# Two GAT layers of a graph network: attention terms and segment maxima kept as node columns, own weights spread by DMA

### Which function is being tuned?

```python
def gat_layer(x, W, a_s, a_d, b, src, dst):
    h = (x @ W).reshape(-1, H, C)
    al_src = jnp.einsum('nhc,hc->nh', h, a_s)
    al_dst = jnp.einsum('nhc,hc->nh', h, a_d)
    e = jax.nn.leaky_relu(al_src[src] + al_dst[dst], NEG_SLOPE)   # slope 0.2
    m = jax.ops.segment_max(e, dst, num_segments=N)
    w = jnp.exp(e - m[dst])
    denom = jax.ops.segment_sum(w, dst, num_segments=N)
    alpha = w / jnp.maximum(denom[dst], 1e-16)
    out = jax.ops.segment_sum(h[src] * alpha[:, :, None], dst, num_segments=N)
    return out.reshape(-1, H * C) + b
# src, dst hold each node's loop to itself as well
x = relu(gat_layer(x, W1, a_src1, a_dst1, b1, src, dst))
x = relu(gat_layer(x, W2, a_src2, a_dst2, b2, src, dst))
```

### What was edited?

The source and target terms are computed by 25 products that give each tile's 8 sums as columns (nodes on the partitions), from `H` as the stationary side and a 128x8 `selectors`. Low row, high row and own logit are worked out on columns of 128x100. Two transposes turn them to rows of 100x128, which go to HBM in one transfer for each kind; the own weight gets its Exp on the columns, is turned as well, and four transfers spread it from HBM over the 32 partitions of each head. `load_rows(1)` and that spreading stand behind tile 1 of the first sweep in SyncE's queue. In the diff some declarations are left out.

```diff
@@ -189,8 +189,8 @@
         table_d = nc.dram_tensor("message_table", [TYPES * NP, D], F32).ap()
-        rows_d = nc.dram_tensor("logit_rows", [2 * HEADS, NP], F32).ap()
-        parts_d = nc.dram_tensor("logit_row_parts", [3, 2 * NP], BF16).ap()
+        rows_d = nc.dram_tensor("logit_rows", [3 * HEADS, NT * TP], F32).ap()
+        parts_d = nc.dram_tensor("logit_row_parts", [3, 2 * NT * TP], BF16).ap()
         rec_d = nc.dram_tensor("sorted_edges", [TP * NCH, 2], I32).ap()
...
@@ -240,7 +243,6 @@
         hp = [tiles[:, 3 * NP + s * 256:3 * NP + (s + 1) * 256].rearrange("p (g n) -> p g n", g=2) for s in range(3)]
-        smaxD = tiles[0:TP, 0:NT * D]
         den = sb("attention_sum", [128, AW])
@@ -249,8 +251,12 @@
         parts = [rows[0:3, s, 1, 0, :].bitcast(BF16).rearrange("p (h n) -> p h n", h=2) for s in range(2)]
-        row_whole, row_rest = sb("row_whole", [TP, RW]), sb("row_rest", [TP, RW])
-        row_parts = sb("row_parts", [TP, 3, RW], BF16)
+        turned_rows = den[0:HEADS * NT, 0:3 * TP].rearrange("p (k n) -> p k n", k=3)
+        row_rest = den[0:2 * NT, 3 * TP:4 * TP]
+        row_parts = den[0:2 * NT, 4 * TP:4 * TP + 3 * TP // 2].bitcast(BF16).rearrange("p (k n) -> p k n", k=3)
+
+        def by_head(a):
+            return a.rearrange("p (h t) -> p h t", h=HEADS)
@@ -444,23 +450,21 @@
-                def out(k, h, a):
-                    sp.dma_start(rows_d[k * HEADS + h:k * HEADS + h + 1, :], a[HC * h:HC * h + 1, :]).then_inc(S("rows_out"), 16)
-                sp.wait_ge(S("low_row"), layer + 1)
+                sp.wait_ge(S("rows_turned"), layer + 1)
+                sp.dma_start(rows_d[0:2 * HEADS, :].rearrange("(k h) (t p) -> (h t) k p", h=HEADS, p=TP),
+                             turned_rows[:, 0:2, :]).then_inc(S("rows_out"), 16)
+                sp.wait_ge(S("row_split"), layer + 1)
+                sp.dma_start(parts_d.rearrange("k (c p) -> c k p", p=TP), row_parts).then_inc(S("parts_out"), 16)
+                sp.wait_ge(S("self_turned"), layer + 1)
+                sp.dma_start(rows_d[2 * HEADS:, :].rearrange("h (t p) -> (h t) p", p=TP), turned_rows[:, 2, :]).then_inc(S("self_out"), 16)
+                sp.wait_ge(S("rows_out"), 16 * (layer + 1))
+                sp.wait_ge(S("parts_out"), 16 * (layer + 1))
+                load_rows(0)
+
+            def own_weights(layer):
+                sp.wait_ge(S("self_out"), 16 * (layer + 1))
                 for h in range(HEADS):
-                    out(1, h, P2)
-                sp.wait_ge(S("rows_out"), 16 * (2 * HEADS * layer + HEADS))
-                sp.dma_start(row_whole[:, :], rows_d[HEADS:HEADS + 2, :].rearrange("h (p c) -> (h p) c", c=RW)).then_inc(S("row_back"), 16)
-                sp.wait_ge(S("high_row"), layer + 1)
-                for h in range(HEADS):
-                    out(0, h, Df if h < 2 else P1)
-                sp.wait_ge(S("row_split"), layer + 1)
-                sp.dma_start(parts_d.rearrange("k (p c) -> p k c", c=RW), row_parts[:, :, :]).then_inc(S("parts_out"), 16)
-                sp.wait_ge(S("rows_out"), 16 * 2 * HEADS * (layer + 1))
-                sp.wait_ge(S("parts_out"), 16 * (layer + 1))
-                sp.wait_ge(S("gat_rows"), layer + 1)
-                load_rows(0)
-                load_rows(1)
+                    sp.dma_start(P3[HC * h:HC * h + HC, :], rows_d[2 * HEADS + h:2 * HEADS + h + 1, 0:NP].to_broadcast([HC, NP])).then_inc(S("self_in"), 16)
@@ -478,6 +482,9 @@
                         sp.dma_start(B[c % 2][0:n, :], count_m[cols_of(t), q * AW:(q + 1) * AW]).then_inc(S(f"block_in{c % 2}"), 16)
+                        if isinstance(t, int) and t == 1 and q == 0:
+                            load_rows(1)
+                            own_weights(layer)
                         if isinstance(t, int) and t == 0 and 0 < q < AQ - 1:
...
@@ -763,10 +771,14 @@
                     product([(W, P1)], [("attended", CH)], "gat_h")
-                product([(asel, H)], [("gat_sel", layer + 1)], "gat_s", ("gat_h_copied", CH * layer))
-                product([(adel, H)], [], "gat_d", ("gat_s_copied", CH * layer))
-                to_node_major(Sf, [("gat_d_copied", CH * (layer + 1))])
-                to_node_major(H, [("s_cols", layer + 1)])
+                pe.wait_ge(S("gat_sel"), layer + 1)
+                pe.wait_ge(S("gat_h_copied"), CH * (layer + 1))
+                for t in range(NT):
+                    n = rows_of(t)
+                    last = mm(SM[0:n, 2 * HEADS * t:2 * HEADS * (t + 1)], H[:, t * TP:t * TP + n], selectors[:, :])
+                last.then_inc(S("columns_summed"), 1)
+                to_node_major(H, [])
+                pe.wait_ge(S("s_cols"), layer + 1)
                 if layer == 0:
@@ -798,12 +810,13 @@
                     last.then_inc(S("seg_turned"), 1)
-                pe.wait_ge(S("smax_spread"), layer + 1)
-                for t in range(NT):
-                    n = rows_of(t)
-                    last = nc.tensor.transpose(BIG[:, t // 4, (t % 4) * TP:(t % 4) * TP + n],
-                                               smaxD[0:n, t * D:(t + 1) * D], ident[0:n, 0:n])
-                last.then_inc(S("smax_turned"), 1)
+                pe.wait_ge(S("columns_made"), layer + 1)
+                for k in range(2):
+                    last = nc.tensor.transpose(SM[0:HEADS * NT, k * TP:(k + 1) * TP], logit[k][:, :], ident)
+                last.then_inc(S("rows_made"), 1)
+                pe.wait_ge(S("rows_turned"), layer + 1)
+                pe.wait_ge(S("self_weight"), layer + 1)
+                nc.tensor.transpose(SM[0:HEADS * NT, 2 * TP:3 * TP], logit[2][:, :], ident).then_inc(S("self_made"), 1)
@@ -830,7 +843,7 @@
-                pe.wait_ge(S("gat_rows"), layer + 1)
+                pe.wait_ge(S("self_turned"), layer + 1)
                 for h in range(2):
@@ -1009,12 +1022,10 @@
             for layer in range(2):
-                for a, made, copied in ((H, "gat_h", "gat_h_copied"), (Sf, "gat_s", "gat_s_copied"),
-                                        (Df, "gat_d", "gat_d_copied")):
-                    for b in range(CH):
-                        act.wait_ge(S(made), CH * layer + b + 1)
-                        A_(chunk(a, b), big[:, b, :], ACT.Copy).then_inc(S(copied), 1)
-                copy_nm(others=1)
+                for b in range(CH):
+                    act.wait_ge(S("gat_h"), CH * layer + b + 1)
+                    A_(chunk(H, b), big[:, b, :], ACT.Copy).then_inc(S("gat_h_copied"), 1)
+                copy_nm()
                 if layer == 0:
@@ -1069,8 +1080,11 @@
-                act.wait_ge(S("self_logit"), layer + 1)
-                A_(P3, P3, ACT.Exp).then_inc(S("self_weight"), 1)
+                act.wait_ge(S("rows_made"), layer + 1)
+                A_(turned_rows[:, 0:2, :], SM[0:HEADS * NT, 0:2 * TP].rearrange("p (k n) -> p k n", k=2), ACT.Copy).then_inc(S("rows_turned"), 1)
+                A_(logit[2][:, :], logit[2][:, :], ACT.Exp).then_inc(S("self_weight"), 1)
+                act.wait_ge(S("self_made"), layer + 1)
+                A_(turned_rows[:, 2, :], SM[0:HEADS * NT, 2 * TP:3 * TP], ACT.Copy).then_inc(S("self_turned"), 1)
@@ -1385,17 +1399,22 @@
             for layer in range(2):
-                o(v.tensor_scalar(asel, block_m, col("as1" if layer == 0 else "as2"), None, ALU.mult))
-                o(v.tensor_scalar(adel, block_m, col("ad1" if layer == 0 else "ad2"), None, ALU.mult))
+                for k, name in enumerate(("as", "ad")):
+                    o(v.tensor_scalar(selectors[:, k * HEADS:(k + 1) * HEADS], block_m[:, 0:D:HC], col(f"{name}{layer + 1}"), None, ALU.mult))
                 signal("gat_sel")
-                dve.wait_ge(S("turned"), 2 * layer + 1)
+                dve.wait_ge(S("columns_summed"), layer + 1)
+                sums = SM[:, 0:2 * HEADS * NT].rearrange("p (t k) -> p t k", k=2 * HEADS)
                 for n, t in ((TP, slice(0, NT - 1)), (TL, slice(NT - 1, NT))):
-                    o(v.tensor_copy(s1[0:n, :].rearrange("p (t h) -> p t h", h=HEADS)[:, t, :],
-                                    bigT[0:n, t, :].rearrange("p t (h c) -> p t h c", c=HC)[:, :, :, 0]))
+                    o(v.tensor_copy(s1[0:n, :].rearrange("p (t h) -> p t h", h=HEADS)[:, t, :], sums[0:n, t, 0:HEADS]))
+                    o(v.tensor_copy(d1[0:n, :].rearrange("p (h t) -> p t h", h=HEADS)[:, t, :], sums[0:n, t, HEADS:2 * HEADS]))
                 o(v.tensor_scalar(s8[:, :], s1[:, :], 0.8, None, ALU.mult))
...
                 signal("s_cols")
+                s_by_head = s1[:, :].rearrange("p (t h) -> p h t", h=HEADS)
+                o(v.tensor_copy(logit[0][:, 0:2 * NT], d1[:, 0:2 * NT]))
+                o(v.tensor_tensor(by_head(logit[2][:, :]), s_by_head, by_head(d1[:, :]), ALU.add))
+                o(v.scalar_tensor_tensor(logit[2][:, :], logit[2][:, :], 0.2, logit[2][:, :], ALU.mult, ALU.max))
                 if layer == 0:
@@ -1430,39 +1449,28 @@
```

(41 more changed lines are left out.)

### Where does the old version spend its time?

One profiled execution on the slowest core, in us unless ns is written; L12 is line 12 of the kernel. 1 busy time (PEld: TensorE's weight loads), 2 busy tenths in 40 slices (PEclk: granted clock), 3 DMA queues, 4 the chain that ended last, 5 costly groups with the idle time before them and its releaser, 6 DMA issues.

```text
span 6281.2 us, 55011 instructions
## 1 busy us (share of the span) xinstructions
PE 3186.6 (51%) x14943; PEld 1713.3 (27%) x14944; DVE 3178.6 (51%) x4163; ACT 1780.2 (28%) x2554; POOL 3820.7 (61%) x2602
## 2 busy tenths in 40 slices
PE   1311111111113657778333677699999944444444
PEld 0211111111111222222333122144444423333333
DVE  4355555444446998998698899812100151111111
ACT  0100000000002437887443698810011151000001
POOL 0377777777777888888787899700000007777774
PEclk6555555555556777887655799999999975555555
DMA  9412121221226953333696333377776642222222
GB/s 410 124 0 0 0 1 0 1 1 0 1 1 222 349 183 103 99 97 73 227 312 220 95 104 100 77 272 261 250 249 232 239 148 71 52 52 52 52 52 41
DMA packets 445126, 757.42 MB, mean 121 GB/s; under 512 B 274047, under 2 KB 351465, under 8 KB 405477
## 3 DMA queue, kind: packets, MB, share of 16 engines
q1 hardware_dynamic: 275056, 698.96, 32.7%
q0 software_dynamic: 163840, 54.71, 9.3%
q10 hardware_dynamic: 6146, 2.68, 0.2%
HBM read 549.51 MB, written 187.36 MB: 117 GB/s over the span
## 4 chain that ended last, share of the span: by engine, by line
PE 23%; issue 21%; POOL 17%; DVE 15%; DMA 14%; ACT 3%; POOLq 1%; SPq 1%; DVEq 0%; ACTq 0%
PE PS L628 19%; POOL edge_weight_and_count L571 12%; POOL tiles L602 6%; DVE tiles L1486 5%; DMA edge_weight_and_count<-weight_and_count,target 5%; DVE feature_major L1421 4%; DMA tiles<-edge_weight_and_count 4%; DMA copies_then_records<-edge_count 3%; DVE tiles L1479 3%; DMA tiles<-message_table,gather_index 2%; PE PS L748 1%; PE PS L932 1%; PE PS L814 1%; DMA message_table<-tiles 1%; ACT copies_then_records L1059 1%
## 5 line engine op out<-in xcount | busy, mean ns | idle before, releaser
L591 POOL DMA_INDIRECT sorted_edges<-record_slot,place_slot x784 | 1581.0, 2017 | 295.9 <-issue 214.0
L571 POOL DMA_INDIRECT edge_weight_and_count<-weight_and_count,target x784 | 1240.8, 1583 | 687.5 <-issue 250.6
L602 POOL DMA_INDIRECT tiles<-message_table,gather_index x808 | 774.4, 958 | 1390.6 <-DMA message_table<-tiles 1144.6
L628 PE MATMUL PS<-tiles 128*64 128x392 f32 (+1 forms) x3200 | 726.1, 581 | 259.7 <-DVE tiles L1486 252.6
L628 PE MATMUL PS<-tiles,node_major 128*128 128x448 f32 (+1 forms) x2100 | 810.7, 547 | 11.1 <-ACT node_major L988 10.7
L932 PE MATMUL PS<-tiles 128*128 128x128 f32 x1616 | 491.8, 460 | 613.3 <-DMA tiles<-message_table,gather_index 613.3
L1486 DVE SCALAR_TENSOR_TENSOR tiles<-tiles,copies_then_records 128x1568 f32<-128x1568 f32 (+1 forms) x400 | 701.7, 1784 | 91.4 <-ACT tiles L1090 73.2
L1421 DVE SCALAR_TENSOR_TENSOR feature_major<-tiles,s,feature_major 128x1600 f32<-128x1600 f32 (+3 forms) x384 | 679.3, 1845 | 47.2 <-ACT tiles L1046 47.1
L932 PEld LDWEIGHTS PS<-tiles 128*128 128x128 f32 x1616 | 374.7, 322 | 730.9 <-issue 730.9
L1633 DVE TENSOR_TENSOR tiles<-lane_row,edges 128x1024 f32<-128x1024 f32 x101 | 123.6, 1226 | 880.4 <-PE PS L932 870.9
L628 PEld LDWEIGHTS PS<-tiles,node_major 128*128 128x128 f32 (+1 forms) x2100 | 400.8, 193 | 398.4 <-issue 382.3
(11 more groups left out here) (241 smaller groups left out, 3740.0 us busy)
## 6 DMA issues: line engine op xcount, KB each, us to landing
tiles<-edge_weight_turned SPq DMA_DIRECT2D x72, 1568.0 KB, 7.2
tiles<-edge_count SPq DMA_DIRECT2D x72, 1568.0 KB, 7.2
tiles<-edge_weight_and_count SPq DMA_DIRECT2D x48, 1600.0 KB, 9.0
edge_weight_and_count<-tiles SPq DMA_DIRECT2D x48, 1568.0 KB, 39.4
copies_then_records<-edge_count SPq DMA_DIRECT2D x192, 392.0 KB, 3.2
tiles<-edge_weight_and_count SPq DMA_DIRECT2D x48, 1536.0 KB
edge_weight_turned<-copies_then_records SPq DMA_DIRECT2D x48, 768.0 KB, 4.8
edge_count<-copies_then_records SPq DMA_DIRECT2D x24, 800.0 KB, 4.4
```

The source lines that it names most:

```text
L571: nc.gpsimd.indirect_dma_start(out=edge_d, out_offset=bass.IndirectOffsetOnAxis(ap=idx[:, s, a:a + 1], axis=0), in_=pay[:, s, a, :], in_of ...
L591: nc.gpsimd.indirect_dma_start(out=rec_d, out_offset=bass.IndirectOffsetOnAxis(ap=place_slot[:, s, a:a + 1], axis=0), in_=rec_slot[:, s, a ...
L602: nc.gpsimd.indirect_dma_start(out=msg[:, s, a, :], out_offset=None, in_=table_d, in_offset=bass.IndirectOffsetOnAxis(ap=gs[:, s, a:a + 1] ...
L628: return nc.tensor.matmul(out_ap, lhsT, rhs, start=start, stop=stop)
```

### What were the times without the change?

| what | value |
|---|---|
| median of 3 runs | 6282.33 us |
| the profiled execution | 6283.1 us, span 6281.2 us |
| mean granted TensorE clock | 0.676 |
| PE / DVE / ACT / POOL busy | 51% / 51% / 28% / 61% |
| chain that ended last | PE 23%, issue 21%, POOL 17%, DVE 15%, DMA 14%, ACT 3% |
| spread of the maxima starts, layer 0 / layer 1 | 2321.45 / 3442.19 us |
| first weighing of the sweep starts, layer 0 / layer 1 | 2374.77 / 3495.45 us |
| products of the layer start, layer 0 / layer 1 | 193.04 / 3003.84 us |

### What happened to the run time?

Run time went down by 1.5%.

The changed kernel took 6190.86 us, the median of 10 runs (6149.94 to 6215.88), against 6278.68 us for the kernel before (10 runs, 6258.7 to 6297.99). The ratio is 0.9853, with a 95% interval of 0.9824 to 0.9882. Applied to the 6282.33 us of the first three runs that is 6190 us: 92 us less, where 74 had been forecast. It stands at the lower edge of the forecast range of 6190 to 6228 us, just outside it (6189.98). On another chip the same kernel gave 0.9848 (0.9805 to 0.9890).

A forecast was written before the change was run, and what follows sets the result against it. Where the change acts, one serial chain and no bandwidth limit was taken to bound the kernel. Seams (2 x 32 us) and layer starts (2 x 4.8) sum to 74 us saved, so 6208 us, range 6190 to 6228.

The forecast's parts named there:

- The seam: Between last segment maximum and first weighing, each layer: 53.3 us shrinks to 18.4 us, saving 35 us, 32 net.
- The 8.5 for the rows: In each seam: loading rows(0) takes 8.5 us of the 18.4 us forecast.
- The bytes moved to tile 2: First sweep: rows(1) and own weights, about 4 MB ahead of tile 2's block, cost 3 us per layer.
- The layer starts: Ahead of each layer: 14.8 us of products and transposes give way to about 10 us, saving 4.8 us per layer.
- the forecast 10 us: Ahead of each layer: 50 column-product instructions take about 10 us, since 56 such instructions took 11.64 us.
- The forecast sum of 74 us: Whole kernel: 2 x 32 us from the seams plus 2 x 4.8 us from the layer starts.
- the 64 set for them: Both seams: 2 x 32 us net, after 3 us per layer for the moved bytes.
- The clock in the sweeps: Sweeps of both layers: forecast to keep their pace, with no saving or loss counted.

### Why the direction and the mechanism were right, and the time came out below the forecast

**The main cause, shown.** The gain is the length of the two chains between the last segment maximum and the first weighing. They shrank from 53.3 us each to 19.2 and 19.0, which is 68.4 us of the gain. With ten VectorE passes of 3.46 us put into each of these chains, and all else as changed, the kernel was at 0.9993 of the time before (0.9963 to 1.0023), against 0.9853 (0.9824 to 0.9882) without them.

**The seam, step by step.** Forecast were 18.4 us: column operations 1.5, transposes and copy 0.9, casts 1.3, store 2.5, rows 8.5, Exp 3.7. The trace has 1.9, 1.1, 1.7, 1.6, 9.1 and 3.8, 19.2 together. Reading each piece from like operations in the trace worked to 0.8 us. The 8.5 for the rows were read too low from their own lines, which give 9.2 (3479.14 to 3488.35). The rows' transfer is now half of the seam.

**The bytes moved to tile 2: mis-sized.** The forecast set 3 us per layer against the gain, since the rows of the second sweep and the own weights (about 4 MB) cross behind tile 1 instead of ahead of the first sweep. They cost 2.0 us of waiting in all in the first 17 tiles of layer 0. The counts of each tile are fetched ahead of their use, and the sweep leaves room: it moved 68 to 151 GB/s in stretches of 45 us, where 226 and 231 GB/s were moved in the two seams. Put ahead of tile 0, the same bytes stretch the seams by 11.3 us each, and the kernel took 0.9912 of the time before (0.9884 to 0.9939). The move in the queue is a real part of the gain, not tidying.

**The layer starts: mis-sized the other way.** The source and target terms as columns were to save 4.8 us at the start of each layer; 4.0 and 2.4 came. The 50 column instructions were even faster than the forecast 10 us, at 7.8 and 8.0; that forecast was read from instructions that stream 128 columns and not 8. But the 25 transposes behind them took 5.5 us and not 2.95, with weight loads of 0.206 us each (5.14 us for 25), which is the pace of the slow clock. In layer 1 the 25 transposes of weight pairs that follow were slow too, 4.65 us against 3.26. With the transposes of `H` put ahead of the column products they took 2.9 us, and the transposes of pairs behind stayed slow, at 4.97. So what stands behind the column products is slow, whatever it is. The granted clock of the stretches says why: it was 0.92 in the first microseconds of the column products and 0.50 (1.2 GHz) in their second half and in the transposes, though TensorE was busy without a gap. What it did before the fall was to stream 8 columns for each load of 128x128 weights. The Trainium skill, page "TensorE: Matmul & The Clock Gate", Part 1, says that the clock is gated by how busy the array has been lately. The trace shows a fall in a stretch in which the profile counts TensorE as wholly busy (3.00 of 3.00 us), so here its busy time alone does not tell the clock.

**A hit by luck.** The forecast sum of 74 us and the 74.8 us of the four stages agree because two misses cancel: the seams gave 4.4 us more than the 64 set for them, and the layer starts 3.2 less than 9.6.

**The clock in the sweeps: left out of the range.** This is the step of the forecast that failed. It said that the sweeps keep their pace, which put their term at nothing, and gave a range of about 20 us to either side, without having seen how far one kernel spreads. The measured 92 us are the 74.8 of the touched stages and 17 more, which lie outside them. The kernel before, unchanged, ran from 6228.89 to 6305.42 us, 39 us for every 0.01 of mean granted clock. Its profiled sweeps took 587 to 629 us each, and those of the changed kernel, with and without the experiments' edits, 587 to 629 as well. A sweep tile is bound by VectorE (5.3 us, the distance of its repeats in the chain) at the full clock and by TensorE (7.15 us, two groups of matmuls 3.57 us apart) at the low one, and how long TensorE stays low varies by execution: in the kernel before, the 48th weighing of a layer came 137.4 to 141.4 us after the first. The two first profiles differ by 116 us, of which 38.5 is one such stretch; read from those two alone, the change looks a third too good. With the transposes put ahead of the column products, and the short seam as changed, the same stretch took 629 us again. The Trainium skill, page "TensorE: Matmul & The Clock Gate", Part 1, puts the penalty of the clock's rise at under 1% of a typical kernel span. The spread between runs is not the same quantity, but here it is 1.2% by itself, and a range has to go by that measurement.

**What stays open.** The touched stages give 74.8 us, and at equal mean clock the whole kernels are 77 us apart, with an error of 2. The plain means, over 52 runs of the kernel before and 18 of the changed one, are 87 us apart, with an error of 6, because the changed kernel's runs had a slightly higher clock. Whether it is granted the higher clock more often, or was lucky, is not shown. In the profiles of the kernel before, the first sweep took 139.6 us to its 48th weighing (mean of 4), in those of all changed kernels 132.6 (mean of 12, from 126.3 to 140.0), which would be 14 us over two layers. It does not hang on the length of the seam: behind the seams drawn out to their old length it took 136.2 and 128.3.

### What carries over to other kernels?

When one value per node stands copied over 32 partitions, keep it as columns and turn it once at the end: seven passes of 3.4 us became six of 0.3. Put bulk loads behind the first blocks that the consumer needs; the same 4 MB cost 11 us a layer in front of tile 0 and 2 us behind tile 1. And before a difference between two profiles is explained, run the kernel before against itself and set each profile's granted clock beside its time; the range of a forecast has to hold at least that spread.

### What did the runs show of the hardware?

Column products of 8 columns with a full 128x128 fp32 weight load took 0.11 us an instruction at the full clock (27 in 3.00 us) and 0.19 us at the low one (16 in 3.00 us), 7.8 us for 50 in all. The clock fell during them in both layers of the changed kernel, whether the transposes stood behind them or ahead of them, with TensorE counted busy all the time. With 28 products of 448 columns and 25 more transposes put ahead of them it fell, in layer 1, only at their end, and the 50 took 5.65 us.

TensorE can stay at the low level although it is nearly always busy. In the first 45 us of the sweep of layer 0, in the kernel before, it was busy for 43 us at 0.50, and only then rose (windows; the first number behind the stretch is its length, then TensorE's busy time, and the clock is third from the end):

```profile
2375.00:2420.00 45.00, 43.29 (x122) 11.10 (x124) 34.84 (x27) 29.38 (x36) 35.57 (x28) 0.50 0.27 65
2420.00:2465.00 45.00, 36.66 (x158) 10.30 (x154) 41.48 (x32) 39.46 (x48) 38.80 (x20) 0.85 0.31 76
2465.00:2510.00 45.00, 33.38 (x174) 10.21 (x172) 45.00 (x36) 43.02 (x52) 41.87 (x11) 1.00 0.36 92
```

In the changed kernel's profile the first 45 us of the same sweep were at 0.94, but with the transposes ahead of the column products they were at 0.50 again, behind an equally short seam. Over all profiles these first 45 us stood at 0.50 to 0.58 in the kernel before (4 sweeps) and at 0.50 to 0.95 in the changed kernels (12 sweeps). What decides it was not found.
